# A mixture-of-experts kernel on one core: slots from ranks, spare part on GpSimd, tiles turned by held row blocks

### Which function is being tuned?

```python
# x: (8, 256, 256), so 2048 tokens of 256; E = 8 experts, HIDDEN = 1024
x_rotated = ...   # a linear map of each token, made from cond, q_right and the gate
logits = x_rotated @ router_w + router_b
top1 = argmax(softmax(logits))
for i in range(E):
    a, g = split(x_rotated @ w1[i] + b1[i], 2)
    y = (a * sigmoid(g)) @ w2[i] + b2[i]
    out += where(top1 == i, y, 0)
return x + out
```

### What does the change do?

Ahead of the tiles: eight warming matmuls become four, the router product is done by 128 tokens in four parts (three before the last block of x is turned, one after), and the logits are transposed ahead of the rotation of x. VectorE takes slots from ranks without the spare tiles; GpSimd works out the spare part and the one-hot of the tile numbers, each token block for itself. The DMA writes of `x_rows` are issued by SyncE, ahead of the loads of w2, and ScalarE splits w1 of the first tile after all of the rotation. In the tiles: only the blocks that a tile holds are turned and split, and TensorE reads the next tile's word one tile earlier. The dead branches are taken out (left out here).

```diff
@@ SyncE
+            for b in range(1, NB // 2, 2):
+                sp.wait_ge(x_rot_done, b + 1)
+                sp.dma_start(x_rows_v[:, 2 * b - 2:2 * b + 2, :], x_rot[:, 2 * b - 2:2 * b + 2, :])\
+                    .then_inc(x_rows_written, 16)
             for h in range(W2U):
                 load_w2(0, h)
@@ GpSimd
+            pool.wait_ge(cnt_ready, 1)
+            for m in range(SPARE):
+                last = G.tensor_single_scalar(over[:, m * NE:(m + 1) * NE], cnt, float((m + 1) * ITEM), ALU.is_gt)
+            link(last)
+            link(G.tensor_tensor(til, over[:, 0:NE], over[:, NE:2 * NE], ALU.add))
+            link(G.tensor_tensor(til, til, over[:, 2 * NE:3 * NE], ALU.add))
+            G.tensor_tensor(spare_from, spare_at[:, :], til, ALU.subtract)
+            for step, (a, b) in zip((1, 2, 4), ((0, 1), (1, 2), (2, 1))):
+                link(G.tensor_tensor(sums[b][:, 4:4 + NE], sums[a][:, 4:4 + NE], sums[a][:, 4 - step:4 + NE - step], ALU.add))
+            pool.sem_inc(spare_ready, 1)
+            link(G.tensor_tensor(delta, spare_end, spare_from, ALU.add))
+            link(G.tensor_tensor(of_token_en, oh[:, :].rearrange("p (e n) -> p e n", n=NB),
+                                 delta.unsqueeze(2).to_broadcast([P, NE, NB]), ALU.mult))
+            for half in (4 * NB, 2 * NB):
+                link(G.tensor_tensor(of_token[:, 0:half], of_token[:, 0:half], of_token[:, half:2 * half], ALU.add))
+            link(G.tensor_tensor(moved[:, :], of_token[:, 0:NB], of_token[:, NB:2 * NB], ALU.add))
+            pool.wait_ge(rank_ready, 1)
+            G.tensor_tensor(q_from[:, :], q_f[:, :], e_from[:, :], ALU.add)
+            link(G.tensor_scalar(past[:, :], q_f[:, :], float(NSUB), float(NSUB), ALU.is_ge, ALU.mult))
+            link(G.tensor_tensor(past[:, :], past[:, :], moved[:, :], ALU.mult))
+            link(G.tensor_tensor(q_from[:, :], q_from[:, :], past[:, :], ALU.add))
+            for n in range(NB):
+                G.tensor_scalar(q_oh[:, n * TS:(n + 1) * TS], iota16[:, 0:TS], q_from[:, n:n + 1], None, ALU.is_equal)\
+                    .then_inc(q_oh_ready, 1)
...
                     pool.wait_ge(xg_turned, (i + 1) * KH)
+                    wait_gathered(i)
                     gather(i + 1)
@@ ScalarE
-            w1_hi_part(0, 0)
-            act.wait_ge(logits_t_ready, 1)
-            nc.scalar.activation(logits_t[:, :], xk_ps[0][:, :], ACT.Identity, bias=rb_rows[:, 0:1])\
-                .then_inc(logits_t_done, 1)
+            for part, cols in enumerate((slice(0, 3 * P), slice(3 * P, 4 * P))):
+                act.wait_ge(logits_t_ready, part + 1)
+                nc.scalar.activation(logits_t[:, cols], xk_ps[part][:, cols], ACT.Identity, bias=rb_rows[:, 0:1])\
+                    .then_inc(logits_t_done, 1)
...
-            for u in range(2, W1U):
+            act.wait_ge(b1_turned, 1)
+            nc.scalar.activation(b1_t[:, :], early_ps[:, 0:P], ACT.Copy).then_inc(b1_t_done, 1)
+            for u in range(W1U):
                 w1_hi_part(0, u)
...
-                    nc.scalar.activation(xr_hi[:, k * ITEM:(k + 1) * ITEM], xk_ps[k][:, :], ACT.Copy)\
+                    nc.scalar.activation(xr_hi[:, k * ITEM:k * ITEM + n], xk_ps[k][:, 0:n], ACT.Copy)\
@@ VectorE
             dve.wait_ge(ranks_ready, 1)
+            V.tensor_copy(cnt, totals).then_inc(cnt_ready, 1)
             link(V.tensor_tensor(base, rows_before, base, ALU.subtract))
-            V.tensor_copy(cnt, totals)
-            V.scalar_tensor_tensor(over, ...)
             link(V.tensor_tensor(pos_en, cum_en, base.unsqueeze(2).to_broadcast([P, NE, NB]), ALU.add))
-            link(V.tensor_reduce(til, over, AX.X, ALU.add))
-            link(V.tensor_tensor_scan(spare_end, ones[:, 0:NE], til, 0.0, ALU.mult, ALU.add))
-            link(V.tensor_tensor(spare_from, spare_end, til, ALU.subtract))
-            link(V.scalar_tensor_tensor(delta, spare_from, float(ITEM), spare_at[:, :], ALU.mult, ALU.add))
-            link(V.scalar_tensor_tensor(ahead_en, pos_en, ...))
-            link(V.tensor_tensor(pos[:, :], pos[:, :], ahead[:, :], ALU.add))
             link(V.tensor_tensor(pos[:, :], pos[:, :], oh[:, :], ALU.mult))
...
-            V.tensor_tensor(q16[:, :], slot_q[:, :], e_steps[:, :], ALU.add)
+            V.tensor_copy(q_f[:, :], slot_q[:, :]).then_inc(rank_ready, 1)
             link(V.tensor_copy(r_f[:, :], slot_r[:, :]))
-            V.tensor_tensor(q_oh[:, :].rearrange("p (n q) -> p n q", n=NB), ...).then_inc(q_oh_ready, 1)
...
             dve.wait_ge(b1_t_done, 1)
-            for s in range(2):
-                dve.wait_ge(gathered[s], 16)
+            w1_lo_part(0, 0)
             w1_lo_part(0, 1)
@@ TensorE
-            keep_warm(early_ps, 8)
+            keep_warm(early_ps, 4)
...
-            for k in range(KH):
-                for g in range(GROUPS):
-                    last = T.matmul(xk_ps[0][g * COLS:(g + 1) * COLS, :], wr_rot[:, k * COLS:(k + 1) * COLS],
-                                    x_t[:, k, g * 512:(g + 1) * 512], start=(k == 0), stop=(k == KH - 1))
+            for g in range(3):
+                last = logits(g)
             last.then_inc(logits_t_ready, 1)
+            pe.wait_ge(x_t_done, 7)
+            pe.wait_ge(x_t_done_v, 1)
+            logits(3).then_inc(logits_t_ready, 1)
...
+            def turn_held(word, i16):
+                with pe.If(f_size(word) >= BLOCKS.index(4)):
+                    turn((3,), i16, end=False)
+                with pe.If(f_size(word) >= BLOCKS.index(3)):
+                    turn((2,), i16, end=False)
+                turn((0, 1), i16)
...
                 with pe.If(((i - 1) & 15) >= NE - 1):
-                    turn(at16)
+                    turn(range(BLOCKS[size]), at16)
...
                     word = pe.snap(next_word, min_val=0, max_val=127)
+                    pe.reg_load(next_word, ctrl[0:1, bass.ds(i + 2, 1)])
...
                     with pe.If(i < NE - 1):
+                        after = pe.snap(next_word, min_val=0, max_val=127)
                         pe.wait_ge(pair_free[NC - RING], at1)
-                        turn(next16)
+                        turn_held(after, next16)
-                    second_product(word, at1, at2, at16)
-                    pe.reg_load(next_word, ctrl[0:1, bass.ds(i + 2, 1)])
+                    second_product(word, at1)
```

More of the change, by code:

```diff
@@ L52, in adaln_moe_ffn_kernel @@
     YB = 3
+    CONSTS = 9
     BANK = (0, 1, 1, 0)
@@ L78, in adaln_moe_ffn_kernel @@
         w1_lo = sb("w1_lo", W1U * UNIT, F32R)
-        w2_hi = sb("w2_hi", max(SPLIT_COLS, 1), F32R)
-        w2_lo = sb("w2_lo", max(SPLIT_COLS, 1), F32R)
+        w2_hi = sb("w2_hi", W2U * UNIT, F32R)
+        w2_lo = sb("w2_lo", W2U * UNIT, F32R)
         arena = sb("arena", NB * DIM)
@@ L146, in adaln_moe_ffn_kernel @@
         in_row = sb("in_row", NE, BF16)
-        e_steps = sb("e_steps", NB)
+        e_from = sb("e_from", NB)
         oh = sb("oh", NB * NE, BF16)
@@ L151, in adaln_moe_ffn_kernel @@
         slot_r = sb("slot_r", NB, I32)
-        q16 = sb("q16", NB, BF16)
+        q_f = sb("q_f", NB)
+        q_from = sb("q_from", NB)
+        past = sb("past", NB)
+        moved = sb("moved", NB)
+        over = sb("over", NE * SPARE)
+        sums = [sb(f"sums{b}", 4 + NE) for b in range(3)]
+        of_token = sb("of_token", NB * NE)
         r_f = sb("r_f", NB)
         idx_f = sb("idx_f", TAB * NSUB)
+        cnt, base, spare_from, delta = (sm[:, a * NE:(a + 1) * NE] for a in range(4))
+        til = sums[0][:, 4:4 + NE]
+        spare_end = sums[1][:, 4:4 + NE]
         def part(a, at, cols):
@@ L159, in adaln_moe_ffn_kernel @@
         TS = TAB * NSUB
-        eq, cum, pos, ahead = (part(work, a * NB * NE, NB * NE) for a in range(4))
+        eq, cum, pos = (part(work, a * NB * NE, NB * NE) for a in range(3))
         slot_oh = part(work, 4 * NB * NE, NB * P // 2).bitcast(F16).rearrange("p (n r) -> p n r", n=NB)
@@ L202, in adaln_moe_ffn_kernel @@
         ranks_ready = sem("ranks_ready")
+        cnt_ready = sem("cnt_ready")
+        rank_ready = sem("rank_ready")
+        spare_ready = sem("spare_ready")
         slots_ready = sem("slots_ready")
@@ L225, in adaln_moe_ffn_kernel @@
         u_hi_done = sem("u_hi_done")
-        u_lo_done = [sem(f"u_lo_done{c}") for c in range(SPLIT_C)]
+        u_lo_done = [sem(f"u_lo_done{c}") for c in range(NC)]
         mm2_done = sem("mm2_done")
@@ L295, in load_tile @@
                 for h in range(W2U):
[L296 to L299, removed]
+                    sp.wait_ge(w2_split, i)
                     load_w2(e, h)
@@ L347, in _ @@
                                     base=-1, pattern=[[1, P]], channel_multiplier=-1).then_inc(consts_ready, 1)
-            nc.gpsimd.iota(spare_at[:, :], pattern=[[-ITEM, NE]], base=(NE - 1) * ITEM, channel_multiplier=0,
+            nc.gpsimd.iota(spare_at[:, :], pattern=[[-1, NE]], base=NE - 1, channel_multiplier=0,
```

(140 more changed lines are left out.)

91 lines of the change are left out of this document (25 added, 66 removed).

### What did one profiled run look like?

One profiled execution on the slowest core, in us unless ns is written; L12 is line 12 of the kernel. 1 busy time (PEld: TensorE's weight loads), 2 busy tenths in 40 slices (PEclk: granted clock), 3 DMA queues, 4 the chain that ended last, 5 costly groups with the idle time before them and its releaser, 6 DMA issues.

```text
span 225.8 us, 4274 instructions
## 1 busy us (share of the span) xinstructions
PE 206.3 (91%) x1505; PEld 194.7 (86%) x1507; DVE 161.8 (72%) x306; ACT 123.7 (55%) x204; POOL 121.4 (54%) x146
## 2 busy tenths in 40 slices
PE   7989855996499999999999999999999999999991
PEld 3858413996499999999999999999999999999990
DVE  5758925857461699649979987995699569983950
ACT  2457831255531757366857758672867366745620
POOL 5000077871350088717878877877387718710751
PEclk9999996799889999999999999999999999999998
DMA  4997525998177017791889779568817891720011
GB/s 135 349 350 270 215 65 166 271 340 286 31 186 255 0 48 252 144 340 44 265 198 311 226 217 285 117 222 212 289 35 250 204 294 55 237 46 0 25 38 35
DMA packets 31555, 41.25 MB, mean 183 GB/s; under 512 B 3112, under 2 KB 27817, under 8 KB 31402
## 3 DMA queue, kind: packets, MB, share of 16 engines
q1 hardware_dynamic: 26082, 28.32, 38.9%
q0 software_dynamic: 4512, 10.50, 19.3%
q10 hardware_dynamic: 936, 2.17, 2.5%
HBM read 36.78 MB, written 6.03 MB: 190 GB/s over the span
## 4 chain that ended last, share of the span: by engine, by line
PE 78%; DVE 8%; issue 6%; POOL 3%; ACT 2%; DMA 2%; DVEq 0%; POOLq 0%; ACTq 0%
PE y_ps L1015 9%; PE y_ps L1017 8%; PE y_ps L1016 8%; PE g_ps L989 8%; PE g_ps L990 7%; PE g_ps L994 7%; PE a_ps L990 7%; PE a_ps L994 7%; PE a_ps L989 7%; DVE arena L770 2%; DMA xg<-x_rows,g_idx 2%; PE y_ps L877 2%; POOL xg L359 1%; PE y_ps L948 1%; DVE u_lo L776 1%
## 5 line engine op out<-in xcount | busy, mean ns | idle before, releaser
L376 POOL DMA_INDIRECT out_dram<-y_out,s_idx x30 | 42.9, 1430 | 49.1 <-DVE y_out L797 38.4
L518 ACT ACTIVATE arena<-g_ps,b_t 128x384 f32<-128x384 f32 (+1 forms) x64 | 34.4, 538 | 56.1 <-PE g_ps L994 56.1
L770 DVE SCALAR_TENSOR_TENSOR arena<-a_ps,b_t,arena 128x384 f32<-128x384 f32 (+1 forms) x64 | 36.2, 565 | 36.9 <-PE a_ps L994 35.4
L359 POOL DMA_INDIRECT xg<-x_rows,g_idx x32 | 37.8, 1180 | 41.6 <-DVE g_idx L732 25.0
L1015 PE MATMUL y_ps<-w_hi,u_hi 128*128 128x256 f32 x168 | 49.1, 292 | 0.4 <-issue 0.2
L1017 PE MATMUL y_ps<-w_hi,u_lo 128*128 128x256 f32 x168 | 48.0, 286 | 1.4 <-issue 1.4
L1016 PE MATMUL y_ps<-w_lo,u_hi 128*128 128x256 f32 x168 | 48.0, 286 | 0.0
L367 POOL DMA_INDIRECT y_out<-in_x_dram,g_idx x32 | 37.5, 1172 | 9.8 <-issue 9.8
L662 DVE TENSOR_TENSOR w_lo<-w_raw,w_hi 128x1024 fp32r<-128x1024 f32 x32 | 37.3, 1221 | 5.2 <-DMA xg<-x_rows,g_idx 4.0
L989 PE MATMUL g_ps<-xr_hi,w_hi 128*128 128x256 f32 (+3 forms) x128 | 37.8, 308 | 0.9 <-ACT xr_hi L506 0.6
L524 ACT ACTIVATE u_hi<-arena 128x384 fp32r<-128x384 f32 (+1 forms) x64 | 30.7, 479 | 14.2 <-DVE arena L770 14.2
(11 more groups left out here) (147 smaller groups left out, 302.4 us busy)
## 6 DMA issues: line engine op xcount, KB each, us to landing
w_raw<-in_L_ffn_w_dram SPq DMA_DIRECT2D x48, 512.0 KB, 6.5
arena<-in_x_dram SPq DMA_DIRECT2D x4, 512.0 KB, 6.2
x_rows<-arena ACTq DMA_DIRECT2D x4, 512.0 KB, 2.8
b_all<-in_L_ffn_b_dram SPq DMA_DIRECT2D x1, 1024.0 KB, 4.9
xg<-x_rows,g_idx POOLq DMA_INDIRECT x32, 6.5
y_out<-in_x_dram,g_idx POOLq DMA_INDIRECT x32, 4.4
out_dram<-y_out,s_idx POOLq DMA_INDIRECT x30, 3.9
rb_rows<-in_L_ffn_router_b_dram ACTq DMA_DIRECT2D x4, 0.0 KB
```

Source lines behind the costliest of these rows:

```text
L359: nc.gpsimd.indirect_dma_start(out=xg[:, s * DIM:(s + 1) * DIM], out_offset=None, in_=x_rows, in_offset=bass.IndirectOffsetOnAxis(ap=g_idx ...
L376: nc.gpsimd.indirect_dma_start(out=out_flat, out_offset=bass.IndirectOffsetOnAxis(ap=s_idx[:, i * NSUB + s:i * NSUB + s + 1], axis=0), in_ ...
L518: nc.scalar.activation(sig[:, c % SIG_RING, 0:n], pair[c % RING][1][:, 0:n], ACT.Sigmoid, bias=b1_t[:, bass.ds(e * (2 * NC) + (NC + c), 1) ...
L770: V.scalar_tensor_tensor(dst, pair[c % RING][0][:, 0:n], b1_t[:, bass.ds(e * (2 * NC) + c, 1)], sig[:, c % SIG_RING, 0:n], ALU.add, ALU.mu ...
```

### How fast was the old version?

| | |
|---|---|
| median of three runs | 228.43 us |
| the profiled execution | 227.55 us, span 225.8 us |
| TensorE (PE) busy | 206.3 us, 91% of the span |
| VectorE (DVE), ScalarE (ACT), GpSimd (POOL) busy | 161.8, 123.7, 121.4 us |
| mean granted TensorE clock | 0.973 |
| PE busy from 0 to 38.3 us | 14.40 + 9.78 + 4.93 us |
| PE busy from 38.3 to 54.7 us (first tile, w1) | 16.39 of 16.40 us, clock 0.86 |
| PE busy from 54.7 to 60.7 us | 1.30 of 6.00 us |
| PE busy from 80 to 205 us | 124.40 of 125.00 us, clock 1.00 |

### What was expected?

TensorE was taken to bound the kernel from first to last expert tile (busy 124.40 of 125.00 us). Gains of 2 + 0.5 + 1.3 + 2.4 = 6.2 us off 228.4 gave 222.3 us, range 218 to 227.5.

### Did it help?

Change in run time: +0.89%.

The changed kernel takes 230.04 us, the median of 23 runs (228.42 to 231.96), against 228.43 us before: ratio 1.0089, 95% interval 1.0065 to 1.0114. It is slower by 1.6 us, or 2.0 us by the ratio. The profiled execution of it took 228.51 us with a span of 226.8 us; it lies 1.5 us under the median, that of the kernel of before 0.9 us, so sums from the two profiles explain less than the medians differ by. TensorE is busy for 205.4 us (206.3 before), GpSimd for 136.0 us (121.4 before), and the mean granted clock of TensorE is 0.962 (0.973 before).

The account below looks back on a forecast made before the run.

Parts of the forecast that it names:

- The step that failed: Preamble: some fifteen GpSimd steps and sixteen comparisons at 0.25 us each keep up with TensorE, leaving about 0.5 us gain.
- its way to the other side: GpSimd's steps twice as long, indices 5 us late, branches adding 3 us: about 233 us; over 2% slower 0.08.
- The front of the preamble: Preamble: half the warming matmuls gone (up to 1.76 us), router product mostly earlier (1.4 us); 2 us of 3.2 taken.
- VectorE's steps: Preamble: steps from the spare sums to the move of the ranks leave the chain, 1.47 us.
- The fourth gather: First tile: no wait for the gather of a block it doesn't hold, about 1.3 us saved.
- The transposes: Tile turns: 22 fewer transposes at 0.11 us each, 2.4 us saved.
- The bubble at the end of the first tile: End of first tile: TensorE's 3.30 us bubble may shrink or grow with the new branches; no term in the sum.

### Why was the prediction wrong?

**The main cause.** The change is slower because GpSimd's new steps, the spare part and the one-hots, hold the index table back. They stand in the chain from 18.42 to 30.22 us; the table is read at 30.52 us against 27.73 before, and the first tile starts 2.6 us later. Put into the old kernel by itself, this part cost 5.1 us (233.14 against 228.0 us); taken out of the changed kernel it gave 2.6 us back (227.47 us).

**The step that failed** put 0.25 us on each of GpSimd's steps, drawn from one row of 283 ns for 128x128 elements, counted some fifteen steps and sixteen comparisons, and concluded that the comparisons keep up with TensorE and that 0.5 us is left. There were eighteen steps, and they took 5.86 us (0.33 us each, with a semaphore between most); a comparison took 364 ns (5.82 us for sixteen). TensorE needs 0.22 us for each of the products they feed. From the counts to the table it was 12.45 us instead of the 8.23 us of before: a loss of 4.2 us in place of the gain of 0.5 us, 4.7 us off. Some 2.6 us of that are the eighteen steps with the handover to them, 1.8 us the comparisons and 0.3 us the end of the chain. The 1.4 us by which the counts came sooner left 2.8 us of the loss at the table. The forecast did price this mechanism, as its way to the other side (steps twice as long, the indices 5 us late), with 8 in 100 for a kernel slower by over 2%. The Trainium skill, GPSIMD Engine Reference, section "4.1 Engine selection", gives elementwise work to VectorE and calls GpSimd about twice as slow for two inputs. The trace agrees with the choice and not with one factor: VectorE made the sixteen one-hots in one instruction of 0.89 us, GpSimd in sixteen instructions of 5.82 us together, while a sum or difference of 8 elements a partition took 0.17 us on VectorE and 0.21 to 0.24 us on GpSimd. No run had GpSimd make the sixteen one-hots in one instruction, so how much is the engine and how much the number of instructions stays open.

**The front of the preamble**, that is fewer warming matmuls and an earlier router product, was put at 2 us. The maxima over the logits start at 14.38 us instead of 16.77, 2.4 us sooner. With half of the warming matmuls gone, the turn of x starts 1.70 us sooner (5.91 instead of 7.61 us). The product that turns the router stayed where it was in time (10.06 and 10.08 us), but six of the eight parts of x are turned ahead of it instead of four, and the last part is through at 11.46 instead of 12.40 us. So 0.9 of the 1.70 us is kept; the rest goes to the clock, since until about 9 us four transposes took 0.85 us in both kernels, at the lower level, and 0.48 us after it. The other 1.5 us come with the router product, which no longer waits for all of x. No run parted the two. One us is lost again at once: the products for the ranks stand behind four blocks of rotation, and VectorE, done at 17.07 us, idles 1.00 us for them.

**VectorE's steps** for the spare part, to be taken off the chain, were put at 1.47 us, and they did go: the ranks are ready 3.0 us sooner (start of their sum 18.99 against 21.99 us), 1.4 us of it from the front. But the chain no longer ran there.

**The fourth gather**, for which the first tile no longer waits, was put at 1.3 us. That reading was wrong from the start: in the trace of before TensorE had idled 0.40 us for that block, and 1.3 us is the distance between two issues. It gave next to nothing: with the tile part alone put into the old kernel the first product starts at 38.12 instead of 38.30 us. With that gather out of the way the first transpose waits for a branch of TensorE's sequencer: it lasted 3.36 us and ended at 35.74 us, when the three blocks needed had landed (35.60 us). The transposes then ran at the lower level of the clock, 0.21 us apart, where most had been 0.11 us apart. In the changed kernel the issue of the first tile's gathers is slower as well, 6.60 against 5.15 us, because VectorE's splits of w1 run beside it: with VectorE's wait for two gathers put back ahead of them, an issue took 1.00 us again instead of up to 1.96. Here the Trainium skill, SBUF — State Buffer, section "🔬 SBUF: two separate sides", says that VectorE and GpSimd lock a port pair against each other for a whole instruction, and that an instruction of VectorE with two inputs in SBUF does so only against a GpSimd operation that reads SBUF. VectorE's splits have two inputs (w_raw and w_hi) and the gathers read their indices from a tile; the trace agrees in direction. Yet the time didn't move (229.95 us): ahead of the first tile TensorE had waited for a gather in neither kernel, and that tile then waited 1.4 us in another place, for VectorE's split of x.

**The transposes** were put at 2.4 us, and together with the fourth gather at 3.7 us. The tile part alone, put into the old kernel, gave 3.2 us (224.84 against 228.0 us). The mechanism was right, 42 transposes instead of 64, but that the sum came so near is partly luck: in the profiled executions, which differ by 2.7 us, TensorE's work shrank by 1.5 us and the idle time, which the sum left out, by 0.8 us. Part of what is missing is the clock: the second product behind this wait ran at the lower level for about 4.1 us, before for 2.5 us.

**The bubble at the end of the first tile** was named and left out of the sum. It is the second cause. TensorE's sequencer stands in branches there while its code is loaded: in all eight profiles each of TensorE's branches longer than 1.8 us, 22 in all, ends 1.32 to 1.53 us after a 16 KB instruction transfer has ended. Such loads use the same DMA engines as the second tile's weights and gathers. With the spare part back on VectorE the first product came 4.25 us sooner, but TensorE then idled 7.36 us at the end of that tile (4.54 us in the changed kernel). Until the first long branch ended it was as long as in the changed kernel (3.68 and 3.72 us); a second code load, at the branch that skips the turn of a fourth block, came on top. That branch took 3.08 us, in the changed kernel 0.23 us, and why is open: no run varied the layout of the code alone. With 1 MB of w2 moved behind the turn of the second tile, the first part fell to 1.21 us, the whole stretch to 4.47 us and the time to 225.06 us; the same edit in the changed kernel gave 227.41 us, with 2.89 us of idle stretch.

**The clock** softened the loss at the first tile. That tile ran at the lower of the two levels until about 43.1 us in both kernels, but it had started 2.6 us later in the changed one, so that less of its work fell there: 2.2 us instead of 5.0 us, worth about 1.3 us (an estimate from the 0.27 and 0.15 us of one product at the two levels).

### What carries over to other kernels?

Before a serial chain moves to another engine, find a row of that engine with an instruction of the same kind and size; where there is none, the sum needs a range for it, and an error per step is multiplied by the length of the chain. Work counts as moved off the path only if the other engine ends sooner: nine VectorE instructions fewer (297 against 306) were worth nothing against twelve us on GpSimd. And look at what a phase that starts sooner will meet: here, code loads behind a flood of weights, which could be thinned by loading 1 MB of them later.

### What did the runs show that was not expected?

- The time of GpSimd's small steps grows far less than their size: 0.21 to 0.24 us for most with 8 elements a partition, 0.40 us for 128 elements, 0.37 us for a comparison and product on 16, 364 ns for one comparison of 44.
- A branch of TensorE can take microseconds: 0.06 to 0.36 us where nothing is loaded, 2.66 and 3.08 us for a load with hardly any other DMA traffic, 5.76 to 6.64 us at the end of the first tile beside the second tile's loads, 4.00 and 4.84 us there with 1 MB less of them, part of it hidden behind queued matmuls. The instruction transfers came in blocks of 16 KB and 8 KB. The Trainium skill, Advanced Engine Details and Errata, section "ISA Cache", gives a line of the instruction cache as 16 KB; the size of the larger transfers agrees.
- While it waited for GpSimd, TensorE was granted less clock. The stretches of the changed kernel (us, PE, PEld, DVE, ACT and POOL busy with counts, PEclk, DMA share, GB/s):

```profile
16.80:30.50 13.70, 8.36 (x61) 6.38 (x62) 6.30 (x27) 10.51 (x14) 10.35 (x34) 0.83 0.65 231
30.50:40.90 10.40, 7.34 (x21) 2.97 (x21) 5.25 (x16) 1.03 (x3) 7.68 (x6) 0.66 0.28 65
```

The fifteen warming matmuls behind the table took 6.07 us instead of 3.40 us, the lower of the two levels (1.2 and 2.4 GHz), after TensorE had idled 3.17 us and then worked on one small product per comparison. With a shorter wait at the end of the first tile the clock was higher, too: from 60 to 70 us it was 1.00 in the changed kernel with the second tile's w2 later (idle 2.89 us), 0.83 without (idle 4.54 us).
